# A slot table with 64-byte rows, semaphores in place of GpSimd's drains, and an earlier load of the context values

## The chip, the cores and the metric

The kernel runs on one core of one Trainium2 chip. The metric is the device time of one execution in microseconds (us); lower is better. The engines are TensorE (PE, with its weight loads PEld), VectorE (DVE), ScalarE (ACT), GpSimd (POOL) and SyncE (SP). SP, ACT and POOL also issue transfers.

## The reference

The input x is 16 batches of 256 tokens with 256 features. Four layers are added to it one after the other, each on the layer-normed x: a correlation attention, a feed-forward net with quantized operands, a sliding-window attention over a context, and a mixture of experts. The change touches the last two.

```python
x = x + _L0_xattn_ref(_layernorm(x), ctx_1024, ctx_1024, ...)      # correlation attention
x = x + _L0_ffn_ref(_layernorm(x), w_gate, w_up, w_down)            # FP4 feed-forward
x = x + _L1_xattn_ref(_layernorm(x), ctx_1024, ctx_1024)            # 16 heads of 16, window of 128
x = x + _L1_ffn_ref(_layernorm(x), router_weight, w1, w2)           # 8 experts, each token goes to 2

def _L1_ffn_ref(hidden_states, router_weight, w1, w2):
    probs = jax.nn.softmax(x @ router_weight, axis=-1)
    _, topk_idx = jax.lax.top_k(probs, 2)
    local_probs = probs * jax.nn.one_hot(topk_idx, 8).sum(axis=1)
    y1, y2 = jnp.split(jnp.einsum('th,ehf->tef', x, w1), 2, axis=-1)
    o = jnp.einsum('tef,efh->teh', jax.nn.silu(y1) * y2, w2)
    return jnp.einsum('teh,te->th', o, local_probs)
```

## The kernel before

The program is a row of stages. Each stage is a block in which every engine runs its own list; a block ends when all engines have come to its end. They are `stage_weights` (to about 21 us), `stage_correlate`, `stage_lags`, `stage_mix_ffn`, `stage_window_attention` (from about 614 us to 1217 us) and `stage_experts` (to the end).

**The slot table.** Tokens are sorted by expert through `table`, a DRAM tensor with 264 x 128 rows of one int32: eight experts with room for all 4,096 tokens each, and one tile of spare rows per expert. Row s holds the number of the token that takes slot s. `stage_weights` fills it with dummy numbers: GpSimd writes the tile `unused` with an iota (L167), ACT stores it with one transfer of 66 rows of 2 KB (L186), stores two blank tiles, and waits for all three before it ends the stage (`k.blanked`). `stage_window_attention` scatters the real numbers into it. `stage_experts` reads 128 rows per job into a column of `k.tokens` (L1777) and gathers these tokens' rows of `x3n`.

**The window attention** runs 16 steps, one per batch n, each with G = 8 groups g of two heads. Per group, PE computes scores, DVE takes the row maxima (L1384), PE computes the transposed scores into c_ps_t (L1596), ACT takes the exponential (L1347), GpSimd cuts the window's two triangles (L1163, L1165) and PE, two groups later, multiplies by the values (L1609). DVE brings the maxima of eight heads to c_mT; GpSimd then issues three transfers from it to c_qst (`pool_max`, L1102), at g = 0 for the second half of the heads and at g = 5 for the first half of the next batch. PE needs them at g = 4 and at g = 0 (`m_in`).

GpSimd's list in a step also has, in code order: the copy of the context values from cv to c_va (`pool_values`, L1156, g = 2), the scales of the layer norm of batch n - 1 (`pool_scale`, L1179 to L1185, g = 3), in even steps the running count per expert of the pair of batches before (`pool_count`, L1193 and L1196, g = 1), in odd steps the slots (`pool_slots`, L1206 to L1209, g = 1), and from step 5 on two scatters at g = 4 and two at g = 7 (`pool_scatter`, L1215; each writes 128 rows of the table). Inside scale, count and slots every instruction depends on the one before, and a `pool.drain()` stands between them. `pool_slots` also waits until the scatters of the pair before have landed (semaphore `scattered`).

After the last step the list goes on without the loop: four scatters, a count, slots, four scatters, a scale, four scatters, and then twice count, slots and four scatters. PE, DVE and ACT do the last batch's output, norm, router and ranking between them. At the end GpSimd waits for all scatters.

**SP's list** in step n (`sp_step`): store the split q of batch n + 2, load cv of batch n + 1, wait for PE's fourth group, load the first half of the stacks c_kst and c_qst of batch n + 2, store x3, x3n and every second step the router's probabilities (L1095, 512 pieces of 32 bytes, one in each row of x3n), wait for PE's eighth group, load the second half of the stacks. cv has one buffer, so its load waits until `pool_values` has copied the batch before (`va_ready`).

Of the kernel before, what the change touches and what calls it, by code (L numbers as in the profile page):

```python
# [17 lines left out]
I32 = mybir.dt.int32  # L18
# [26 lines left out]
WIDE = D + EXPERTS  # L45

# [69 lines left out]
def stage_weights(nc, k, w, x3n, table, out):  # L116


    with ExitStack() as ctx:
# [7 lines left out]
        unused = sb("unused", [ROWS // 4, 4, P], I32)  # L127
# [5 lines left out]
        with nc.Block() as block:  # L133
# [15 lines left out]
            def _(pool):  # L149
# [814 lines left out]
def stage_window_attention(nc, k, ctx_in, k_parts, q_parts, w1, w2, router, x3n, table, out):  # L964
# [12 lines left out]
    with ExitStack() as ctx:  # L977
# [32 lines left out]
        token = sb("r_token", [P, 2 * TT], I32)  # L1010
# [15 lines left out]
         counted, ranked, picked_ready, slots_ready, scattered, wr_loaded, out_stored, p_stored, summed, v_taken) = (  # L1026
            sem("r_" + n) for n in (
                "moments", "scaled", "normed", "turned", "xT_out", "l_done", "l_out", "shifted", "exped", "p_ready", "chosen",
                "counted", "ranked", "picked", "slots", "scattered", "wr_loaded", "out_stored", "p_stored", "summed", "v_taken"))
# [49 lines left out]

        def sp_store_x3(sp, n):  # L1080
# [23 lines left out]
        def sp_step(sp, n, i, p):  # L1104
            if has(n + 2):
                sp_store_q(sp, n + 2)
            if has(n + 1):
                sp.wait_ge(va_ready, n + 1)
                sp.sem_inc(seen, 1)
                sp.dma_start(cv[:], tok(ctx_in, n + 1)).then_inc(ld_cv, 16)  # L1110
            if has(n + 2):
# [3 lines left out]
                sp_stack_q(sp, n + 2, p, 0)  # L1115
            if earlier(n, 1):
# [11 lines left out]
        with nc.Block() as block:  # L1128
            @block.sync
            def _(sp):  # L1130
# [43 lines left out]
            def pool_scale(pool, n, p):  # L1174
# [4 lines left out]
                nc.gpsimd.tensor_scalar(spread3[:], moments[:, :, 1], EPS, None, ALU.add)  # L1179
                pool.drain()  # L1180
                nc.gpsimd.tensor_tensor(rstd3[:, p], spread3[:], k.neghalf[:, 0:TT], ALU.pow)
                pool.drain()
                nc.gpsimd.tensor_tensor(spread3[:], moments[:, :, 0], rstd3[:, p], ALU.mult)
# [3 lines left out]
            def pool_count(pool, ready, read, t0, t1):  # L1187
# [4 lines left out]
                if t0 == 0:  # L1192
                    nc.gpsimd.tensor_copy(k.count[:, 0], k.count[:, 2 * TT])  # L1193
                    pool.drain()
                for t in range(t0, t1):
                    m = nc.gpsimd.tensor_tensor(k.count[:, t + 1], k.count[:, t], chosen[:, t], ALU.add)  # L1196
                    if t < t1 - 1:
                        pool.drain()
                m.then_inc(counted, 1)

            def pool_slots(pool, j, ready, landed, t0, t1):
# [5 lines left out]
                nc.gpsimd.tensor_tensor(places[:, 0, t0:t1], both_slots[:, t0:t1], places[:, 1, t0:t1], ALU.subtract)  # L1207
                pool.drain()
                nc.gpsimd.tensor_copy(slot[:, :, t0:t1], places[:, :, t0:t1]).then_inc(slots_ready, 1)  # L1209

            def pool_scatter(pool, t, ready):
                pool.wait_ge(slots_ready, ready)
                pool.sem_inc(taken, 1)
                for c in range(2):
                    pool.indirect_dma_start(table, bass.IndirectOffsetOnAxis(ap=slot[:, c, t:t + 1], axis=0),  # L1215
                                            token[:, t:t + 1], None).then_inc(scattered, 16)

            @block.gpsimd
            def _(pool):
# [17 lines left out]
                def step(n, i, p):  # L1237
                    for g in range(G):
# [11 lines left out]
                        if g == 1 and p == 0 and earlier(n, 4):  # L1250
                            pool_count(pool, i - 1, i - 2, 0, 2 * TT)
# [7 lines left out]
                pool.wait_ge(k.blanked, 48)  # L1259
# [791 lines left out]
```

## Time and profile before

| | us |
|---|---|
| median of 3 runs | 1572.2 (1568.86 to 6253.36) |
| profiled execution, its own time | 1575.28 |
| its span | 1573.6 |
| PE busy | 1159.2 (74% of the span) |
| DVE busy | 803.5 (51%) |
| GpSimd busy | 763.4 (49%) |
| ACT busy | 439.9 (28%) |

The profile is one execution. An engine's busy time leaves out register, semaphore and transfer-issuing instructions. The chain that ended last is only a few pieces long in this profile and says nothing on the stages before the last, so the stages are read from stretches of time, from waits by line, and from instructions in order of time. "PEclk" is the granted clock of TensorE as a share of the full 2.4 GHz. A wait put down to "issue" has no releaser that the profile shows.

### The profile page before, as it was taken

How to read it: one execution, taken by the hardware profiler on the slowest of the kernel's cores; microseconds unless marked ns; L12 is line 12 of the kernel's file. 1: busy time of each engine (PE TensorE's matmuls, PEld its weight loads, DVE VectorE, ACT ScalarE, POOL GpSimd, SP SyncE). 2: the span in 40 equal slices, each digit the busy share in tenths (PEclk: the TensorE clock that was granted, in tenths of full speed). 3: DMA queues.
4: the chain of work that ended last, by engine and by line, in shares of the span. 5: the costliest groups of instructions: out<-in, count | busy, mean ns of one | idle time of the engine just before them, and what ended most of it. 6: DMA issues, size and time to landing. Idle time of an engine off the chain costs nothing. (4 is left out here: it accounts for less than half of the span.)

```text
span 1573.6 us, 24210 instructions
## 1 busy us (share of the span) xinstructions
PE 1159.2 (74%) x6053; PEld 791.5 (50%) x6054; DVE 803.5 (51%) x1891; ACT 439.9 (28%) x820; POOL 763.4 (49%) x995
## 2 busy tenths in 40 slices
PE   4886238999999963899577776867100899999994
PEld 4775125666666641555344444544100676666663
DVE  2664836888888853677455555454101222222221
ACT  1443012222222211555233433324000222222221
POOL 1565314666666641556445464546321455555553
PEclk8998668999999985999787888788555899999997
DMA  5565121111110003456575757552000344333332
GB/s 165 189 215 190 54 68 34 41 40 40 40 40 20 0 24 101 113 143 153 84 100 83 120 75 112 89 93 63 7 7 1 49 56 60 54 57 58 56 59 34
DMA packets 107204, 117.42 MB, mean 75 GB/s; under 512 B 28508, under 2 KB 90973, under 8 KB 107151
## 3 DMA queue, kind: packets, MB, share of 16 engines
q1 hardware_dynamic: 78690, 74.75, 23.0%
q0 software_dynamic: 22848, 32.99, 10.2%
q10 hardware_dynamic: 5613, 9.05, 2.3%
q8 instruction: 24, 0.39, 0.1%
q14 instruction: 29, 0.24, 0.1%
HBM read 78.13 MB, written 38.22 MB: 74 GB/s over the span
## 5 line engine op out<-in xcount | busy, mean ns | idle before, releaser
L1384 DVE TENSOR_REDUCE c_negmax<-c_ps_s 128x2 f32<-128x512 f32 x256 | 165.3, 684 | 142.5 <-PE c_ps_s L1584 142.2
L1347 ACT ACTIVATE c_probs<-c_ps_t 128x1024 f32<-128x1024 f32 x128 | 130.8, 1022 | 200.8 <-PE c_ps_t L1596 200.3
L1910 PE MATMUL e_ps_h<-w,e_xT 128*128 x568 | 184.1, 468 | 1.5 <-ACT e_xT L1816 1.5
L1794 POOL DMA_INDIRECT out_dram<-e_y,e_row x71 | 112.0, 1578 | 130.8 <-DMA out_dram<-e_y,e_row 109.1
L922 PE MATMUL f_ps_h<-guT,b_qT 128*128 128x352 f32 x512 | 164.3, 476 | 3.8 <-ACT b_qT L769 3.7
L1596 PE MATMUL c_ps_t<-c_qst,c_kst 99*128 99x256 bf16 x512 | 91.1, 308 | 80.7 <-DMA c_qst<-c_mT 79.9
L1609 PE MATMUL c_ps_o<-c_probs,c_va 128*32 128x256 f32 x1024 | 129.5, 391 | 28.1 <-POOL c_probs L1165 28.0
L1910 PEld LDWEIGHTS e_ps_h<-w,e_xT 128*128 128x128 f32 x568 | 103.3, 192 | 49.6 <-issue 4.0
L922 PEld LDWEIGHTS f_ps_h<-guT,b_qT 128*128 128x128 f32 x512 | 98.0, 196 | 58.6 <-issue 10.6
L1582 PE MATMUL c_ps_s<-c_kst,c_qst 96*128 96x256 bf16 x512 | 109.3, 307 | 6.3 <-DVE c_negmax L1384 3.4
L933 PE MATMUL f_ps_d<-dnT,f_hqT 128*128 128x256 f32 (+1 forms) x384 | 97.3, 396 | 17.7 <-DVE x L840 15.8
L1927 PE MATMUL e_ps_y<-w,e_gT 128*128 (+1 forms) x426 | 104.9, 382 | 5.1 <-DVE e_y L1851 5.1
L1596 PEld LDWEIGHTS c_ps_t<-c_qst,c_kst 99*128 99x128 bf16 x512 | 47.7, 107 | 120.6 <-issue 65.9
L1163 POOL TENSOR_SCALAR_AFFINE_SELECT c_probs<-c_probs 128x256 f32<-128x256 f32 x128 | 53.4, 417 | 107.9 <-ACT c_probs L1347 103.5
L1787 POOL DMA_INDIRECT e_x<-x3n,e_idx x71 | 69.7, 981 | 53.9 <-DVE e_idx L1857 40.1
L933 PEld LDWEIGHTS f_ps_d<-dnT,f_hqT 128*128 128x128 f32 (+1 forms) x384 | 70.2, 192 | 44.4 <-issue 29.6
L1609 PEld LDWEIGHTS c_ps_o<-c_probs,c_va 128*32 128x32 f32 x1024 | 47.1, 110 | 82.8 <-POOL c_probs L1165 43.3
L725 POOL TENSOR_TENSOR f_tmp<-f_val,f_unit 128x704 f32<-128x704 f32 x32 | 53.6, 1675 | 69.0 <-DVE f_unit L620 69.0
L1927 PEld LDWEIGHTS e_ps_y<-w,e_gT 128*128 128x128 f32 (+1 forms) x426 | 75.9, 191 | 13.2 <-issue 5.6
L1584 PE MATMUL c_ps_s<-mask,identb 128*128 128x256 bf16 x256 | 78.4, 306 | 0.0
L1215 POOL DMA_INDIRECT table<-r_token,r_slot x64 | 64.9, 1014 | 18.6 <-issue 13.1
L1850 DVE COPY e_row<-tokens 128x1 int32 (+1 forms) x71 | 10.9, 154 | 120.6 <-DMA out_dram<-e_y,e_row 117.1
(284 smaller groups left out, 2168.8 us busy)
## 6 DMA issues: line engine op xcount, KB each, us to landing
k_parts<-a_kp POOLq DMA_DIRECT2D x16, 384.0 KB, 3.0
c_kst<-k_parts SPq DMA_DIRECT2D x32, 192.0 KB
q_parts<-c_qp SPq DMA_DIRECT2D x16, 384.0 KB, 13.8
c_qst<-q_parts SPq DMA_DIRECT2D x32, 192.0 KB
w<-in_L_ffn_w_dram ACTq DMA_DIRECT2D x8, 704.0 KB, 6.4
a_x<-in_x_dram SPq DMA_DIRECT2D x16, 256.0 KB, 3.6
a_ctx<-in_ctx_dram SPq DMA_DIRECT2D x16, 256.0 KB, 4.4
a_ck<-in_ctx_heads_dram SPq DMA_DIRECT2D x16, 256.0 KB, 3.3
```

The source lines that it names most:

```text
L922: a = nc.tensor.matmul(ps_h[:, q, 0:HALF], qT[:, p, t, c], k.guT[:, c, q * HALF:(q + 1) * HALF], start=(c == 0), stop=(c == CH - 1))
L933: a = nc.tensor.matmul(ps_d[:, 0:D], hqT[0:w_, f], k.dnT[0:w_, f], start=(f == 0), stop=(f == FCH - 1))
L1347: nc.scalar.activation(probs[:, g % 4], ps_t[:].rearrange("p h (t s) -> p h t s", t=TT), ACT.Exp).then_inc(exp_done, 1)
L1384: nc.vector.tensor_reduce(negmax[:, h], ps_s[:, j].rearrange("p (t s) -> p t s", t=TT), X, ALU.max, negate=True).then_inc(max_done, 1)
L1582: nc.tensor.matmul(ps_s[:, j, t * S:(t + 1) * S], qst[0:KS, p, h, t * P:(t + 1) * P], kst[0:KS, p, h], start=(t == 0), stop=False, skip_gr ...
L1584: m = nc.tensor.matmul(ps_s[:, j, P:P + S], k.identb[:], k.mask[:].rearrange("p a t -> p (a t)"), start=False, stop=True, skip_group_check ...
L1596: m = nc.tensor.matmul(ps_t[:, j, t * S:(t + 1) * S], kst[0:KM, p, h, t * P:(t + 1) * P], qst[0:KM, p, h], start=(t == 0), stop=(t == TT - ...
L1609: m = nc.tensor.matmul(ps_o[q:q + 32, h // 4], va[:, p, t, h], probs[:, g % 4, j, t], start=(t == 0), stop=(t == TT - 1), tile_position=(0 ...
L1787: pool.indirect_dma_start(xb[:, p], None, x3n, bass.IndirectOffsetOnAxis(ap=idx[:, p:p + 1], axis=0)).then_inc(ld[p], 16)
L1794: pool.indirect_dma_start(out, bass.IndirectOffsetOnAxis(ap=row[:, p:p + 1], axis=0), yt[:, p], None, compute_op=ALU.add).then_inc(added, 16)
L1910: m = nc.tensor.matmul(ps_h[:, p, q, 0:EF], xT[:, p, c], w1[:, bass.ds(off + (c * 2 * EF + q * EF), EF)], start=(c == 0), stop=(c == CH - 1))
L1927: m = nc.tensor.matmul(ps_y[:, 0:D], gT[0:r, c], w2[0:r, bass.ds(off + c * D, D)], start=(c == 0), stop=(c == ECH - 1))
```

## The change

1. The table's rows become 64 bytes: LINE = 16 equal int32. `unused`, `numbers`, `token` and `k.tokens` get a last dimension of 16; the scatter writes 16 numbers per row; the expert stage takes the first of 16. ACT fills the table with four transfers in place of one, each with pieces of 64 bytes, and waits for six transfers.
2. In `pool_scale`, `pool_count` and `pool_slots` the drains are replaced by semaphores that each instruction raises and the next waits for.
3. The load of cv for batch n + 2 is issued in step n behind the first half of the stacks, in place of the load for batch n + 1 ahead of them. The load for batch 1 is issued before the loop.
4. The first four scatters behind the loop move into the last step, two at g = 3 and two at g = 6.

```diff
+LINE = 16
@@ stage_weights
-        unused = sb("unused", [ROWS // 4, 4, P], I32)
+        unused = sb("unused", [P, ROWS // 4, LINE], I32)
-                nc.gpsimd.iota(unused[:], [[0, 4], [1, P]], base=B * S, channel_multiplier=0).then_inc(blanks, 1)
+                nc.gpsimd.iota(unused[:], [[0, ROWS // 4], [0, LINE]], base=B * S, channel_multiplier=1).then_inc(blanks, 1)
-                nc.gpsimd.iota(k.numbers[:], [[P, NT]], base=0, channel_multiplier=1).then_inc(ids, 1)
+                nc.gpsimd.iota(k.numbers[:], [[P, NT], [0, LINE]], base=0, channel_multiplier=1).then_inc(ids, 1)
-                act.dma_start(table.rearrange("(q a) o -> q (a o)", q=ROWS // 4), unused[:].rearrange("q a p -> q (a p)")).then_inc(k.blanked, 16)
+                for q in range(4):
+                    rows = table[q * (ROWS // 4) * P:(q + 1) * (ROWS // 4) * P]
+                    act.dma_start(rows.rearrange("(a p) o -> p a o", p=P), unused[:]).then_inc(k.blanked, 16)
-                act.wait_ge(k.blanked, 48)
+                act.wait_ge(k.blanked, 16 * 6)
@@ stage_window_attention
+        def sp_load_values(sp, n):
+            sp.wait_ge(va_ready, n)
+            sp.sem_inc(seen, 1)
+            sp.dma_start(cv[:], tok(ctx_in, n)).then_inc(ld_cv, 16)
@@ sp_step
-            if has(n + 1):
-                sp.wait_ge(va_ready, n + 1)
-                sp.sem_inc(seen, 1)
-                sp.dma_start(cv[:], tok(ctx_in, n + 1)).then_inc(ld_cv, 16)
             if has(n + 2):
                 sp.wait_ge(st_done, G * n + 4)
                 sp.sem_inc(seen, 1)
                 sp_stack_k(sp, n + 2, p, 0)
                 sp_stack_q(sp, n + 2, p, 0)
+                sp_load_values(sp, n + 2)
@@ pool_scale
-                nc.gpsimd.tensor_scalar(spread3[:], moments[:, :, 1], EPS, None, ALU.add)
-                pool.drain()
+                nc.gpsimd.tensor_scalar(spread3[:], moments[:, :, 1], EPS, None, ALU.add).then_inc(scale_step, 1)
+                pool.wait_ge(scale_step, n * 3 + 1)
...
@@ pool_count
                 for t in range(t0, t1):
-                    m = nc.gpsimd.tensor_tensor(k.count[:, t + 1], k.count[:, t], chosen[:, t], ALU.add)
-                    if t < t1 - 1:
-                        pool.drain()
-                m.then_inc(counted, 1)
+                    pool.wait_ge(count_step, j * (2 * TT + 1) + t + 1)
+                    nc.gpsimd.tensor_tensor(k.count[:, t + 1], k.count[:, t], chosen[:, t], ALU.add).then_inc(count_step, 1)
+                pool.wait_ge(count_step, j * (2 * TT + 1) + t1 + 1)
+                pool.sem_inc(counted, 1)
@@ pool_slots
-                nc.gpsimd.tensor_tensor(places[:, 0, t0:t1], both_slots[:, t0:t1], places[:, 1, t0:t1], ALU.subtract)
-                pool.drain()
+                nc.gpsimd.tensor_tensor(places[:, 0, t0:t1], both_slots[:, t0:t1], places[:, 1, t0:t1], ALU.subtract).then_inc(slot_step, 1)
+                pool.wait_ge(slot_step, ready)
+                pool.sem_inc(taken, 1)
@@ pool_scatter
-                                            token[:, t:t + 1], None).then_inc(scattered, 16)
+                                            token[:, t], None).then_inc(scattered, 16)
@@ gpsimd, step
                             if g in (4, 7):
                                 pool_scatter(pool, g // 5, i - 1)
+                            if not has(n + 1) and g in (3, 6):
+                                pool_scatter(pool, TT + g // 5, i - 1)
...
                 last = B // 2 - 1
-                pool_scatter(pool, TT, last - 1)
-                pool_scatter(pool, TT + 1, last - 1)
@@ stage_experts
-                        sp.dma_start(k.tokens[:, bass.ds(n, 1)], table[bass.ds(first, P)]).then_inc(listed[p], 16)
+                        sp.dma_start(k.tokens[:, bass.ds(n, 1)].rearrange("p j o -> p (j o)"), table[bass.ds(first, P)]).then_inc(listed[p], 16)
-                    nc.vector.tensor_copy(idx[:, p:p + 1], k.tokens[:, bass.ds(n, 1)]).then_inc(idx_ready, 1)
+                    nc.vector.tensor_copy(idx[:, p:p + 1], k.tokens[:, bass.ds(n, 1), 0]).then_inc(idx_ready, 1)
@@ xattn_ffn
-    table = scratch("table", (ROWS * P, 1), I32)
+    table = scratch("table", (ROWS * P, LINE), I32)
```

## Rows read from the trace of the kernel before

**Rows 1.** Busy time in stretches: start:end, length, engines' busy us, PEclk, DMA share, GB/s.
```profile
649.59:740.41 90.82, 80.60 (x688) 50.79 (x686) 65.76 (x154) 51.19 (x67) 50.36 (x117) 1.00 0.58 145
739.39:1103.68 364.29, 265.15 (x1850) 167.14 (x1848) 186.75 (x440) 135.71 (x171) 183.23 (x387) 0.82 0.58 94
1120.00:1200.00 80.00, 9.95 (x42) 8.91 (x42) 12.64 (x57) 2.12 (x5) 19.50 (x38) 0.50 0.03 7
```

**Rows 2.** Busy time in single steps of the attention loop, engines PE, PEld, DVE, ACT, POOL.
```profile
676.10:696.70 20.60, 19.99 (x175) 12.56 (x173) 15.60 (x35) 12.78 (x17) 12.38 (x28) 1.00 0.50 121
696.70:721.50 24.80, 20.52 (x174) 13.07 (x173) 18.44 (x47) 12.89 (x18) 12.54 (x29) 1.00 0.66 171
721.50:742.40 20.90, 20.50 (x178) 13.03 (x176) 16.41 (x38) 12.82 (x17) 13.04 (x34) 1.00 0.53 121
...
887.75:923.50 35.75, 26.66 (x173) 16.23 (x172) 21.00 (x46) 13.14 (x17) 17.43 (x35) 0.79 0.66 117
```

**Rows 3.** Waits of PE, 560 to 755 us, then 755 to 1105: us, times, longest.
```profile
PE c_ps_t L1596 <- DMA c_qst<-c_mT: 3.6, 3, 1.3
...
PE c_ps_t L1596 <- DMA c_qst<-c_mT: 76.3, 13, 10.9
```

**Rows 4.** Instructions in order of time at one wait: start, us, engine, line, operation.
```profile
760.64 1.65 POOL L1102 DMA_DIRECT2D c_qst<-c_mT  x3
...
777.02 1.04 PE L1596 MATMUL c_ps_t<-c_qst,c_kst 99*128 99x256 bf16 x4 [10.94 <-DMA c_qst<-c_mT]
```

**Rows 5.** In order of time: the last scatter and the next stage's first transfer.
```profile
1199.94 0.96 POOL L1215 DMA_INDIRECT table<-r_token,r_slot  x1 [0.31 <-issue]
...
1216.98 0.37 SPq L1777 DMA_DIRECT2D tokens<-table  x1
```

**Rows 6.** Stretches after the last scatter; the last two columns are DMA share and GB/s.
```profile
1201.50:1202.00 0.50, 0.00 (x0) 0.00 (x0) 0.00 (x0) 0.00 (x0) 0.00 (x0) 0.50 0.05 1
...
1202.00:1216.00 14.00, 0.00 (x0) 0.00 (x0) 0.00 (x0) 0.00 (x0) 0.00 (x0) 0.50 0.00 0
```

**Rows 7.** GpSimd by line, 1105 to 1216 us: busy, mean ns | idle before, releaser.
```profile
L1215 POOL DMA_INDIRECT table<-r_token,r_slot x20 | 19.4, 972 | 7.9 <-issue 5.1 <-POOL r_slot L1209 2.5 <-DVE r_chosen L1451 0.3
L1196 POOL TENSOR_TENSOR count<-count,r_chosen 128x8 f32<-128x8 f32 x8 | 1.6, 202 | 45.0 <-issue 44.4
L1181 POOL TENSOR_TENSOR r_rstd<-r_spread,neghalf 128x2 f32<-128x2 f32 x1 | 0.7, 725 | 12.0 <-issue 12.0
```

**Rows 8.** A prob store's issue (in order of time), and stretches while another moves.
```profile
729.85 0.40 SPq L1095 DMA_DIRECT2D x3n<-r_prob  x1
...
1101.00:1101.25 0.25, 0.10 (x2) 0.10 (x4) 0.00 (x0) 0.25 (x1) 0.25 (x2) 1.00 0.48 28
1101.25:1101.50 0.25, 0.25 (x4) 0.15 (x6) 0.00 (x0) 0.15 (x1) 0.25 (x2) 1.00 0.61 40
```

**Rows 9.** Transfers by line: count, median us from issue to landing.
```profile
out_dram<-e_y,e_row POOLq DMA_INDIRECT x71, 3.8
```

**Rows 10.** The weights stage in order of time: GpSimd, ACT's issue, ACT after the stage.
```profile
1.96 0.28 POOL L154 TENSOR_SCALAR_AFFINE_SELECT ident<-zeros 128x128 f32<-128x128 f32 x1 [0.25 <-POOL zeros L151]
3.81 0.57 POOL L167 IOTA unused<- 66x512 int32 x1
4.68 0.61 ACTq L186 DMA_DIRECT2D table<-unused  x1
21.32 1.28 ACT L368 ACT_TABLE_LOAD   x1 [21.32 <-PEq L133]
```

**Rows 11.** The context values in one step, in order of time.
```profile
752.52 1.26 SPq L1077 DMA_DIRECT2D c_qst<-q_parts  x3
753.32 0.61 POOL L1156 COPY c_va<-c_cv 128x512 f32<-128x512 f32 x1 [2.46 <-DMA c_cv<-in_ctx_dram]
764.82 7.23 SPq L1110 DMA_DIRECT2D c_cv<-in_ctx_dram  x1
```

**Rows 12.** Stretches with the weight loads, and with a store of 1 KB rows.
```profile
7.00:14.50 7.50, 4.01 (x12) 3.42 (x13) 1.92 (x7) 0.00 (x0) 0.00 (x0) 1.00 0.93 302
...
1139.00:1139.50 0.50, 0.00 (x0) 0.00 (x0) 0.35 (x5) 0.00 (x0) 0.24 (x2) 0.50 0.98 350
```

More of the change, by code:

```diff
@@ L1009, in stage_window_attention @@
         slot = sb("r_slot", [P, 2, 2 * TT], I32)
-        token = sb("r_token", [P, 2 * TT], I32)
+        token = sb("r_token", [P, 2 * TT, LINE], I32)
         ps_s = psum("c_ps_s", [P, 2, 512])
@@ L1025, in stage_window_attention @@
         (x3_moments, x3_scaled, x3_normed, x3_turned, x3T_out, l_done, l_out, shifted, exped, p_ready, chosen_ready,
-         counted, ranked, picked_ready, slots_ready, scattered, wr_loaded, out_stored, p_stored, summed, v_taken) = (
+         counted, ranked, picked_ready, slots_ready, scattered, wr_loaded, out_stored, p_stored, summed, v_taken, scale_step,
+         count_step, slot_step) = (
             sem("r_" + n) for n in (
                 "moments", "scaled", "normed", "turned", "xT_out", "l_done", "l_out", "shifted", "exped", "p_ready", "chosen",
-                "counted", "ranked", "picked", "slots", "scattered", "wr_loaded", "out_stored", "p_stored", "summed", "v_taken"))
+                "counted", "ranked", "picked", "slots", "scattered", "wr_loaded", "out_stored", "p_stored", "summed", "v_taken", "scale_step",
+                "count_step", "slot_step"))
         x3_stored = [sem("r_x3_stored0"), sem("r_x3_stored1")]
@@ L1178, in pool_scale, with pool_count @@
                 pool.sem_inc(taken, 1)
-                nc.gpsimd.tensor_scalar(spread3[:], moments[:, :, 1], EPS, None, ALU.add)
-                pool.drain()
-                nc.gpsimd.tensor_tensor(rstd3[:, p], spread3[:], k.neghalf[:, 0:TT], ALU.pow)
-                pool.drain()
-                nc.gpsimd.tensor_tensor(spread3[:], moments[:, :, 0], rstd3[:, p], ALU.mult)
-                pool.drain()
+                nc.gpsimd.tensor_scalar(spread3[:], moments[:, :, 1], EPS, None, ALU.add).then_inc(scale_step, 1)
+                pool.wait_ge(scale_step, n * 3 + 1)
+                nc.gpsimd.tensor_tensor(rstd3[:, p], spread3[:], k.neghalf[:, 0:TT], ALU.pow).then_inc(scale_step, 1)
+                pool.wait_ge(scale_step, n * 3 + 2)
+                nc.gpsimd.tensor_tensor(spread3[:], moments[:, :, 0], rstd3[:, p], ALU.mult).then_inc(scale_step, 1)
+                pool.wait_ge(scale_step, n * 3 + 3)
+                pool.sem_inc(taken, 1)
                 nc.gpsimd.tensor_scalar(shift3[:, p], spread3[:], -1.0, None, ALU.mult).then_inc(x3_scaled, 1)
-            def pool_count(pool, ready, read, t0, t1):
+            def pool_count(pool, j, ready, read, t0, t1):
                 pool.wait_ge(chosen_ready, ready)
@@ L1192, in pool_count @@
                 if t0 == 0:
-                    nc.gpsimd.tensor_copy(k.count[:, 0], k.count[:, 2 * TT])
-                    pool.drain()
+                    nc.gpsimd.tensor_copy(k.count[:, 0], k.count[:, 2 * TT]).then_inc(count_step, 1)
                 for t in range(t0, t1):
-                    m = nc.gpsimd.tensor_tensor(k.count[:, t + 1], k.count[:, t], chosen[:, t], ALU.add)
-                    if t < t1 - 1:
-                        pool.drain()
-                m.then_inc(counted, 1)
+                    pool.wait_ge(count_step, j * (2 * TT + 1) + t + 1)
+                    nc.gpsimd.tensor_tensor(k.count[:, t + 1], k.count[:, t], chosen[:, t], ALU.add).then_inc(count_step, 1)
+                pool.wait_ge(count_step, j * (2 * TT + 1) + t1 + 1)
+                pool.sem_inc(counted, 1)
             def pool_slots(pool, j, ready, landed, t0, t1):
@@ L1206, in pool_slots @@
                 nc.gpsimd.tensor_copy(token[:, t0:t1], k.numbers[:, bass.ds(j * (2 * TT) + t0, t1 - t0)])
-                nc.gpsimd.tensor_tensor(places[:, 0, t0:t1], both_slots[:, t0:t1], places[:, 1, t0:t1], ALU.subtract)
-                pool.drain()
+                nc.gpsimd.tensor_tensor(places[:, 0, t0:t1], both_slots[:, t0:t1], places[:, 1, t0:t1], ALU.subtract).then_inc(slot_step, 1)
+                pool.wait_ge(slot_step, ready)
+                pool.sem_inc(taken, 1)
                 nc.gpsimd.tensor_copy(slot[:, :, t0:t1], places[:, :, t0:t1]).then_inc(slots_ready, 1)
@@ L1271, in _ @@
                 for t in range(0, 2 * TT, TT):
-                    pool_count(pool, last + 1 + t // TT, last + t // TT, t, t + TT)
+                    pool_count(pool, last, last + 1 + t // TT, last + t // TT, t, t + TT)
                     pool_slots(pool, last, last + 1 + t // TT, last * (4 * TT * 16), t, t + TT)
@@ L1849, in y_evac @@
                     after(dve, added, n * 16 - 16)
-                    nc.vector.tensor_copy(row[:, p:p + 1], k.tokens[:, bass.ds(n, 1)])
+                    nc.vector.tensor_copy(row[:, p:p + 1], k.tokens[:, bass.ds(n, 1), 0])
                     nc.vector.tensor_copy(yt[:, p], ps_y[:, 0:D]).then_inc(y_out, 1)
@@ L1981, in xattn_ffn @@
         k.shift = sb("shift_x", [P, NT])
-        k.numbers = sb("numbers", [P, NT], I32)
+        k.numbers = sb("numbers", [P, NT, LINE], I32)
         k.earlier = sb("earlier", [P, EXPERTS, EXPERTS])
@@ L1988, in xattn_ffn @@
         k.job_row = sb("job_row", [1, JOBS + 1], I32)
-        k.tokens = sb("tokens", [P, JOBS + 1], I32)
+        k.tokens = sb("tokens", [P, JOBS + 1, LINE], I32)
         k.blanked = sem("blanked")
```

7 lines of the change are left out of this document (4 added, 3 removed).

## The prediction

> **What bounds the kernel now.** I began with the busy time by stretch, because the change touches three stages that have nothing to do with one another [rows 1]. The reader should see two things there. The first four full steps of the attention loop take 90.8 us, 22.7 each, at a granted clock of 1.00; the next eleven, in which the slot table is scattered, take 364.3, which is 33.1 each, at 0.82. The work of the tensor engine per step is about the same; the steps grew by 10.4 us, 115 us in all. And the 80 us after the loop hold 10 us of tensor work at clock 0.50: there a serial chain runs, and GpSimd is in every link.
>
> Next I read steps one by one [rows 2]. Without scatters they alternate between 20.6 to 20.9 and 24.8. In the short ones TensorE is busy for practically the whole step, so about 20.6 us is the floor while PE keeps its full clock. With scatters one took 35.8 at 0.79.
>
> The waits of TensorE say where the difference comes from [rows 3]: on c_qst<-c_mT, the three small transfers of the row maxima, PE waited 3.6 us before the scatters began and 76.3 us after. One such wait in order of time [rows 4]: GpSimd issues the maxima at 760.6, right behind two scatters, and they let PE go only at 777.0. So a transfer issued behind a scatter isn't seen as complete until the scatter has landed, and a scatter lands late.
>
> How late, the end of the stage shows. The last of four scatters is issued at 1199.9, and the first transfer of the next stage, which waits for all of them, at 1217.0 [rows 5]. The DMA engines move the last packets by 1202.0 and then do nothing for 14 us [rows 6]. The packets aren't slow; their writes are. Four scatters, issued 1.27 us apart from 1196.1 on, land at about 1216, with under 1 us for the stage's end: 4.8 us each.
>
> The same lateness appears as idle GpSimd before count L1196 and r_rstd L1181 [rows 7]: 44.4 and 12.0 us behind nothing but a drain. A drain there waits for the scatters too. In the tail these 56.4 us are wholly on the path, since PE idles.
>
> **The change, part by part.** The sum is made against the profiled run's own 1575.3 us, 3.1 above the median of 1572.2.
>
> *Rows of 64 bytes.* With 4-byte rows the tokens of one expert in a tile sit in neighbouring slots, so many writes of a scatter hit the same few bytes of HBM. I take it that this conflict makes the landing slow. The trace has a small write without it: 512 pieces of 32 bytes, 1056 bytes apart, stored in the step from 721.5 to 742.4 [rows 2, 8]. That step took 20.9 us and held nothing up. How a 64-byte scatter lands was not seen. The bounds: each scatter holds up the next by 4.8 us, as now; or it lands like the expert stage's scatter of 128 separate rows of 1 KB with an add, 3.8 us from issue [rows 9], with several in flight, so that four end some 3 us after the last is issued. I take the second: a row that no other write touches is what both have in common.
>
> A rule speaks against this part. The Trainium skill, DMA: Bandwidth & Descriptors, section Specifications, says that below 512 bytes the DMA does a read-modify-write. By it 64 bytes would be as bad as 4, and the sum would be that of the first rival below; the unharmed step with 32-byte pieces does not agree with it as the cause.
>
> *In the loop*, scatters and maxima then cost only GpSimd's time. Per step that is 16.7 us busy [rows 1], two groups of three maxima at 1.6 [rows 4], four gaps of 0.3 behind scatters [rows 5], and about 0.8 for new semaphore waits (a wait of GpSimd on itself costs 0.25 [rows 10]; three to five a step, with nothing set against them for the drains): 21.9 us. That is above PE's 20.6, with jitter between the two, so I take 23 a step. Eleven steps: 253 against 364.3, **111 us less**. Bounds: 20.6 a step (138 less), and 26.1, today's long step plus the 1.3 by which GpSimd's work passes PE's (77 less).
>
> *Values half a batch sooner.* Every other step GpSimd waits for cv at the third group. Now the load is issued at 764.8, at the end of a step, for a copy early in the next; it would be issued after the first half of the q stack, at about 753.8 [rows 11]. The 11 us won are more than the 2.5 of the wait seen there. SP now waits there for the copy of values, at 753.3, which comes before SP gets through its previous wait, so the stores of x3, x3n, prob and the second half of the stacks behind it aren't delayed. Long steps fall from 24.8 to 21 twice in the first four: **7 us less**; in later steps it is contained in the 23. At the worst it gives 0.
>
> *The tail.* Four drain waits go, 56.4 us, for four or five hops of 0.25 each: 55 less. What is late next is the chain through PE, DVE and the scatters' issue, which already stands between the drains. Four scatters move into the last step, 4 x 1.27 = 5 less here [rows 5], of which 3 return since that step gets no other relief on GpSimd. The end, 16 us after the last scatter was done issuing, falls to 4 (landing and barrier): 12 less. **69 less**; 60 if the landing of 32-byte prob rows or of the scatter before pool_slots shows up.
>
> *Blanking the table.* Before, 66 rows of 2 KB; now 264 x 128 = 33,792 rows of 64 bytes, 2,112 per DMA engine, and the activation engine waits for them before the weights stage may end. Nothing covers more than the stage's 21.3 us [rows 10]. The 512 rows of 32 bytes took (0.48 + 0.61) x 0.25 x 16 = 4.4 engine-us, 8.5 ns each, within half a microsecond [rows 8], 15.6 ns per row and engine. A 1 KB packet goes at 350 GB/s over 16 engines, 47 ns [rows 12]. Those are my bounds; 64 bytes is nearest the 32-byte row and the run is long, so I take 20 ns: 42 us. The iota that fills the source doubles from 0.57 [rows 10], so packets start at about 7; the engines are 93% busy with weights until 14.5 [rows 12], some 8 us; landing 2. The stage ends at 59 instead of 21: **38 us more** (14 at 8.5 ns, 95 at 47).
>
> *The rest*: wider numbers, token and tokens tiles add tenths of a microsecond on GpSimd, beside the blanking or inside the 23. The job list reads 64 instead of 4 bytes for each of the same 128 rows, issued ahead of use: nothing, unless reading delays the first gather, under 1 us.
>
> Sum: 38 - 111 - 7 - 69 = -149; 1575.3 - 149 = 1426, and 1423 from the median. I say 1425.
>
> **Rivals.**
> *1. Landing stays slow.* If it is the count of small writes and not their sharing of bytes, steps stay at 33 us. Without drains the tail is then limited by landing: eight scatters in the last step need 38 us and the step has some 25, leaving 13, and sixteen more 77, so the end comes near 1195 instead of 1217. 1575 + 38 - 7 - 22 = 1584: no change. For it: all scatters land at one even rate, 4.8 us. Against: the unharmed step with small pieces.
> *2. Blanking decides (the slower side).* 187 us gained elsewhere are eaten at 187 / 2,112 = 89 ns per row and engine, and 2% are lost at 104. At the scatter's rate of 4.8 us for 128 rows, were that a limit of HBM on every small write, blanking alone takes 33,792 x 37.5 ns = 1267 us, and the kernel over 2600. For it: nothing in the trace writes small rows for long. Against: 8.5 to 15.6 ns for 32 bytes.
> *3. GpSimd takes the wait's place.* 21.9 us of its own work a step against PE's 20.6, with cuts late: 26.1 a step, 34 more than forecast, and blanking at 35 ns another 32: about 1491. For it: the two loads differ by 1.3 us only. Against: PE takes the cut tiles two groups late, so GpSimd may fall behind in one group and catch up in the next.
>
> **How the numbers follow.** Forecast as summed 0.60, its own range 1385 to 1480; rival 3, or a landing only halved (half of the 10.4 us a step comes back, 57 more: 1482), 0.20, 1480 to 1520; rival 1 0.11, around 1584, of which 0.02 with dear blanking beyond 1604; rival 2 0.09, from 1604 up. To hold eight in ten the range is 1385 to 1520. A measurement of this kernel tells about 2%, 31 us, from no change. Faster 0.80; same 0.09; slower 0.11.
>
> **What would show it.** Right: steps of 21 to 24 us from the sixth on at a clock near 1.00; PE's wait on c_qst<-c_mT a few us; idle before the count adds and the rstd power in the tail under 0.5 us each; under 5 us from the last scatter to the first tokens load; the first load of x at about 60 us instead of 21.7. Wrong: maxima still landing 10 us and more after a scatter (rival 1); the weights stage beyond 100 us (rival 2); cuts that PE waits for in every group at a full clock (rival 3).

## The result, and the profile after

The changed kernel takes 1391.1 us (median of four runs, 1389.84 to 1395.8); the kernel before took 1570.5 beside it. One of the four runs of the kernel before took 6253.4 us and is left out of the ratio. The ratio is 0.8873, 95% interval [0.8838, 0.8909]: 11% faster, inside the forecast's range of 1385 to 1520, near its low end and 34 us below the 1425 that was named. The profiled execution took 1395.8 us, its span 1394.2, at a mean granted clock of 0.911 in place of 0.866.

Stretches of the profile after: the four steps before the scatters, the eleven with them, two single ones of these, and the tail from the last step's output to the first load of the token lists (start:end, length, busy us of PE, PEld, DVE, ACT, POOL, granted clock, DMA share, GB/s).

```profile
668.21:753.22 85.01, 79.77 (x684) 49.75 (x684) 65.26 (x152) 51.10 (x65) 51.24 (x117) 1.00 0.63 155
753.22:993.36 240.14, 220.42 (x1850) 137.86 (x1850) 178.67 (x440) 134.54 (x171) 190.57 (x391) 0.99 0.56 143
...
775.16:796.76 21.60, 21.32 (x177) 13.15 (x178) 16.78 (x46) 12.74 (x16) 17.77 (x38) 1.00 0.61 138
796.76:818.38 21.62, 20.06 (x173) 12.73 (x174) 18.31 (x42) 12.86 (x17) 17.21 (x36) 1.00 0.69 181
...
993.36:1035.97 42.61, 9.95 (x42) 8.90 (x42) 13.90 (x60) 3.14 (x6) 21.73 (x40) 0.50 0.07 17
```

Beside [rows 1] and [rows 2] the reader should see that the same 1850 matmuls of the eleven steps lie in 240.1 us instead of 364.3, 21.8 a step, at a clock of 0.99. TensorE is busy 220.4 us of them; before it was 265.2. Of the 124.2 us won, 44.7 are thus the matmuls themselves, which ran at 0.82 before, and 79.4 are idle time.

TensorE's longest waits in these eleven steps of the kernel after (us, times, longest), against [rows 3]:

```profile
PE c_ps_o L1619 <- POOL c_probs L1174: 9.7, 8, 2.5
PE c_ps_t L1606 <- DMA c_qst<-c_mT: 7.0, 12, 1.0
```

The wait for the row maxima fell from 76.3 us, up to 10.9 at a time, to 7.0, up to 1.0. What replaced it at the top is GpSimd's cuts, 9.7 us. GpSimd is busy 190.6 of the 240.1 us and idle for 49.6.

The weights stage of the kernel after, in order of time (start, us, engine, line), and its stretch from 20 to 36 us; [rows 10] has ACT_TABLE_LOAD, the next stage's first instruction on ACT, at 21.32:

```profile
5.36 24.04 ACTq L189 DMA_DIRECT2D table<-unused  x4
29.43 6.23 ACTq L190 DMA_DIRECT2D x3n<-blank  x1
38.68 1.28 ACT L371 ACT_TABLE_LOAD   x1 [38.68 <-PEq L134]
...
20.00:36.00 16.00, 0.00 (x0) 0.00 (x0) 0.47 (x2) 0.00 (x0) 0.00 (x0) 0.53 0.80 86
```

The stage became 17.4 us longer. In the 16 us shown the 64-byte rows move practically alone, at 86 GB/s.

GpSimd in the tail of the kernel after, by line, and the end of the stage in order of time, against [rows 7] and [rows 5]:

```profile
L1206 POOL TENSOR_TENSOR count<-count,r_chosen 128x8 f32<-128x8 f32 x8 | 1.6, 201 | 0.6
L1190 POOL TENSOR_TENSOR r_rstd<-r_spread,neghalf 128x2 f32<-128x2 f32 x1 | 0.7, 723 | 0.1
...
1028.36 0.96 POOL L1225 DMA_INDIRECT table<-r_token,r_slot  x1 [0.30 <-issue]
...
1035.97 0.38 SPq L1787 DMA_DIRECT2D tokens<-table  x1
```

The 56.4 us before these two lines are gone, and the next stage starts 7.6 us after the last scatter's issue, not 17.0.

### The profile page after: what moved, and what is told of

Read it like the earlier page. It is cut to its first block and busy times, and to the rows that moved or that the text cites. A ratio compares the mean times of both kernels' runs of the same rounds, so it can differ in the third digit from the quotient of the medians.

```text
span 1394.2 us, 24186 instructions
## 1 busy us (share of the span) xinstructions
PE 1117.1 (80%) x6053; PEld 762.3 (55%) x6054; DVE 792.1 (57%) x1891; ACT 438.5 (31%) x820; POOL 769.1 (55%) x995
## 3 DMA queue, kind: packets, MB, share of 16 engines
q1 hardware_dynamic: 78690, 75.31, 20.9%
## 5 line engine op out<-in xcount | busy, mean ns | idle before, releaser
L1394 DVE TENSOR_REDUCE c_negmax<-c_ps_s 128x2 f32<-128x512 f32 x256 | 164.4, 682 | 44.7 <-PE c_ps_s L1594 44.1
L1357 ACT ACTIVATE c_probs<-c_ps_t 128x1024 f32<-128x1024 f32 x128 | 131.1, 1024 | 106.3 <-PE c_ps_t L1606 105.1
L1619 PE MATMUL c_ps_o<-c_probs,c_va 128*32 128x256 f32 x1024 | 122.1, 385 | 11.7 <-POOL c_probs L1174 11.7
L1592 PE MATMUL c_ps_s<-c_kst,c_qst 96*128 96x256 bf16 x512 | 98.8, 285 | 7.7 <-DVE c_negmax L1394 4.1
L1797 POOL DMA_INDIRECT e_x<-x3n,e_idx x71 | 69.7, 981 | 43.2 <-DVE e_idx L1867 29.5
L1606 PE MATMUL c_ps_t<-c_qst,c_kst 99*128 99x256 bf16 x512 | 79.1, 277 | 11.5 <-DMA c_qst<-c_mT 9.8
L1937 PEld LDWEIGHTS e_ps_y<-w,e_gT 128*128 128x128 f32 (+1 forms) x426 | 76.4, 193 | 12.1 <-issue 4.3
L1860 DVE COPY e_row<-tokens 128x1 int32 (+1 forms) x71 | 10.9, 154 | 125.0 <-DMA out_dram<-e_y,e_row 121.6
L1874 DVE COPY e_gate<-e_x 128x1 f32 x71 | 10.9, 154 | 116.1 <-PE e_ps_x L1909 116.1
L1838 ACT ACTIVATE e_sg<-e_ps_h 128x352 f32<-128x352 f32 x71 | 32.9, 464 | 131.9 <-PE e_ps_h L1920 131.9
```

What stands on the lines that cost most here:

```text
L1357: nc.scalar.activation(probs[:, g % 4], ps_t[:].rearrange("p h (t s) -> p h t s", t=TT), ACT.Exp).then_inc(exp_done, 1)
L1394: nc.vector.tensor_reduce(negmax[:, h], ps_s[:, j].rearrange("p (t s) -> p t s", t=TT), X, ALU.max, negate=True).then_inc(max_done, 1)
L1592: nc.tensor.matmul(ps_s[:, j, t * S:(t + 1) * S], qst[0:KS, p, h, t * P:(t + 1) * P], kst[0:KS, p, h], start=(t == 0), stop=False, skip_gr ...
L1606: m = nc.tensor.matmul(ps_t[:, j, t * S:(t + 1) * S], kst[0:KM, p, h, t * P:(t + 1) * P], qst[0:KM, p, h], start=(t == 0), stop=(t == TT - ...
L1619: m = nc.tensor.matmul(ps_o[q:q + 32, h // 4], va[:, p, t, h], probs[:, g % 4, j, t], start=(t == 0), stop=(t == TT - 1), tile_position=(0 ...
L1797: pool.indirect_dma_start(xb[:, p], None, x3n, bass.IndirectOffsetOnAxis(ap=idx[:, p:p + 1], axis=0)).then_inc(ld[p], 16)
```

## The experiments

Each row is one profile, in us: when the first load of x is issued (the end of the weights stage), steps 1 to 4, steps 5 to 15, the tail; then the median of the runs and its ratio to the kernel before in the same runs, with the interval (the kernel before took 1560.2 to 1570.5 there; its row is the one beside the kernel after).

| kernel | x load | 1 to 4 | 5 to 15 | tail | median | ratio |
|---|---|---|---|---|---|---|
| before | 21.7 | 90.8 | 364.3 | 113.3 | 1570.5 | 1 |
| after | 39.0 | 85.0 | 240.1 | 42.6 | 1391.1 | 0.887 [0.884, 0.891] |
| a: 64-byte rows alone | 39.0 | 90.2 | 287.9 | 49.8 | 1451.8 | 0.929 [0.925, 0.933] |
| b: all but the rows | 26.2 | 84.1 | 361.9 | 83.3 | 1535.5 | 0.981 [0.977, 0.986] |
| c: after, with drains | 38.8 | 85.2 | 277.6 | 44.6 | 1426.2 | 0.913 [0.910, 0.917] |
| d: after, values late | 39.1 | 88.5 | 290.8 | 41.8 | 1445.3 | 0.926 [0.923, 0.930] |
| e: after, 32-byte rows | 38.2 | 84.6 | 238.4 | 42.6 | 1389.1 | 0.888 [0.884, 0.893] |
| f: after, 4 bytes written | 39.2 | 84.1 | 239.2 | 43.0 | 1391.1 | 0.891 [0.886, 0.895] |
| g: after, long blanking | 22.5 | 84.4 | 237.7 | 42.6 | 1370.9 | 0.879 [0.875, 0.882] |
| h: after, stalls of 3.9 | 39.1 | 85.0 | 276.3 | 41.7 | 1426.3 | 0.913 [0.908, 0.918] |
| j: after, stalls of 1.5 | 39.1 | 84.9 | 258.6 | 42.4 | 1410.6 | 0.900 [0.896, 0.904] |
| i: after, scatters back | 39.1 | 84.5 | 232.7 | 47.7 | 1390.1 | 0.888 [0.884, 0.892] |
| k: g, copy on ACT | 22.5 | 84.8 | 240.5 | 41.9 | 1373.4 | 0.879 [0.876, 0.883] |

**The rows, alone and left out.** Kernel a is the kernel before with part 1 of the change only; kernel b is the kernel after with 4-byte rows and the old blanking.

```diff
 a, on the kernel before:
+LINE = 16
-    table = scratch("table", (ROWS * P, 1), I32)
+    table = scratch("table", (ROWS * P, LINE), I32)
...
 b, on the kernel after:
-LINE = 16
+LINE = 1
...
```

> The kernel before with only the 64-byte rows (and their blanking); drains, the load of the values and the four scatters behind the loop stay as they were. Theory of the prediction (scatters land late because of the narrow rows, and everything else waits for the landing): steps with scatters fall from 33.1 to about 24 us (100 less), the four drains in the tail fall from 56 to some 14 us (42 less) since they wait for a landing of about 3.5 us, the stage's end gives 9, blanking costs 17: about 1440. Rival (the drains themselves are what costs, and the row size does nothing): about 1590, the blanking on top of the time before.

> The changed kernel with rows of 4 bytes again, blanked with 2 KB rows as before; semaphores for drains, the earlier load and the moved scatters stay. Theory of the prediction: steps with scatters stay near 33 us, the tail is limited by the landing of the scatters, some 20 us shorter than before, the first four steps 6 us shorter: about 1540. Rival (drains): the tail falls by 70 and the steps by some us, under 1470.

The loop and the tail of a, and its GpSimd in the tail by line:

```profile
756.58:1044.43 287.85, 243.81 (x1850) 151.60 (x1850) 186.13 (x440) 134.84 (x170) 186.21 (x387) 0.91 0.47 120
...
1044.43:1094.19 49.76, 9.95 (x42) 8.91 (x42) 13.89 (x60) 3.14 (x6) 25.64 (x44) 0.54 0.06 15
...
L1199 POOL TENSOR_TENSOR count<-count,r_chosen 128x8 f32<-128x8 f32 x8 | 1.6, 204 | 4.6 <-issue 4.1
L1184 POOL TENSOR_TENSOR r_rstd<-r_spread,neghalf 128x2 f32<-128x2 f32 x1 | 0.7, 724 | 1.1 <-issue 1.1
```

The loop and the tail of b; TensorE's wait for the maxima in its loop; GpSimd's longest wait in its tail:

```profile
734.23:1096.08 361.85, 257.58 (x1850) 163.69 (x1850) 178.55 (x440) 135.95 (x170) 188.75 (x391) 0.79 0.54 94
...
1096.08:1179.42 83.34, 9.94 (x42) 8.90 (x42) 14.00 (x60) 3.14 (x6) 21.60 (x40) 0.50 0.03 7
...
PE c_ps_t L1604 <- DMA c_qst<-c_mT: 96.3, 14, 16.0
...
POOL r_token L1213 <- DMA table<-r_token,r_slot: 31.0, 3, 16.6
```

The rows bring 76.4 of the loop's 124.2 us by themselves and 63.5 of the tail's 70.7, though a still has all its drains. The theory's 1440 for a and 1540 for b came within 12 and 5 us of the times. Look at the two lines of a: GpSimd idles 5.2 us before them in the tail, where it idled 56.4 [rows 7]. So in the tail the drains were not the cost; the scatters behind which they stood were. Kernel b shows it from the other side. It has no drains in these chains, and the same time comes back under another name: `pool_slots` waits 31.0 us until the scatters of the pair before have landed. In b's loop 2.4 us are won. (Its weights stage ended 4.5 us later than before. Of these, 4.2 lie in three groups of TensorE's own matmuls, L242, L250 and L253, which take 9.1 us in b, where they took 4.8 before; why stays open.)

**Width or distance.** Kernel e has rows of 32 bytes. Kernel f keeps a row every 64 bytes, but a scatter writes only 4 of them, so its writes are as small and as many as before, and only their distance differs. (The expert stage reads the first number of a row alone.)

```diff
 e:
-LINE = 16
+LINE = 8
 f:
-nc.gpsimd.tensor_copy(slot[:, :, t0:t1], places[:, :, t0:t1])...
+nc.gpsimd.tensor_scalar(slot[:, :, t0:t1], places[:, :, t0:t1], float(LINE), None, ALU.mult)...
-pool.indirect_dma_start(table, ..., token[:, t], None)
+pool.indirect_dma_start(table.rearrange("r (o a) -> (r o) a", a=1), ..., token[:, t, 0:1], None)
```

> The changed kernel with rows of 32 bytes (8 numbers) in place of 64. Theory of shared bytes (a scatter lands late because up to 16 of its writes go to the same 64 bytes): now at most 2 share them, the landing grows by well under 1 us, 1380 to 1400. Rival (any write narrower than 64 bytes is slow by itself): landing as slow as with 4 bytes, about 1555. The blanking has as many rows of half the bytes: the weights stage ends at about 39 us as now if a row has a fixed price, at about 30 if bytes count.

> The changed kernel with rows 64 bytes apart as now, but each scatter writes only the first 4 bytes of a row (the slots are multiplied by 16). Theory of shared bytes: no two writes meet in one row, so about 1391 as now. Rival (narrow writes are slow by themselves): the late landings come back with the dear blanking on top, about 1555.

TensorE's wait for the maxima in the loop of f:

```profile
PE c_ps_t L1606 <- DMA c_qst<-c_mT: 6.6, 12, 1.2
```

Writes of 4 bytes cost 96.3 us of this wait where they lie next to each other and 6.6 where they lie 64 bytes apart. So it is the distance, not the width. What goes on between neighbouring writes (the same bytes written one after the other, or all of them going to one small part of the memory) is not shown. The Trainium skill (DMA: Bandwidth & Descriptors, section Specifications) has the DMA do a read-modify-write below 512 bytes; f, at 0.891 against 0.887 with 64-byte writes, shows that writes of 4 bytes cost no more here than writes of 64. 32 bytes of distance are enough (e); less was not tried.

The blanking of e, in order of time, and its stretch from 20 to 34 us, behind which the blank tiles move too:

```profile
4.92 22.84 ACTq L189 DMA_DIRECT2D table<-unused  x4
...
37.82 1.28 ACT L371 ACT_TABLE_LOAD   x1 [37.82 <-PEq L134]
...
20.00:34.00 14.00, 1.92 (x8) 1.08 (x7) 1.02 (x2) 0.00 (x0) 0.00 (x0) 0.64 1.43 43
```

Half the bytes ended 0.9 us sooner. At 86 GB/s in 64-byte rows an engine of 16 needs 64 x 16 / 86 = 11.9 ns a row, at 43 GB/s in 32-byte rows 32 x 16 / 43 = 11.9 as well. The price is one per piece. (The DMA share above 1 in this row is not read here.)

**Blanking in long pieces.** Kernel g lays the source out so that 32,768 of the 33,792 rows go in 128 contiguous runs of 16 KB; the last 1,024 stay single.

```diff
-unused = sb("unused", [P, ROWS // 4, LINE], I32)
+unused = sb("unused", [P, ROWS, LINE], I32)
...
+act.dma_start(table[0:2 * P * P].rearrange("(p a) o -> p (a o)", p=P), unused[:, 0:2 * P].rearrange("p a o -> p (a o)")).then_inc(k.blanked, 16)
+act.dma_start(table[2 * P * P:].rearrange("(a p) o -> p a o", p=P), unused[:, 2 * P:]).then_inc(k.blanked, 16)
```

> The changed kernel with the same table blanked by pieces of 16 KB (32,768 rows) and only 1,024 rows in pieces of 64 bytes; GpSimd's iota for the source is 4,224 in place of 1,056 elements long. If the blanking costs by the number of pieces, the weights stage ends at 22 to 24 us in place of 38.7: about 1376. If it costs by its bytes, there is no gain: 1391; if the longer iota decides, the stage ends at 26 or later.

The weights stage of g in order of time, and its eleven steps:

```profile
8.74 0.40 ACTq L188 DMA_DIRECT2D table<-unused  x1
9.17 0.47 ACTq L189 DMA_DIRECT2D table<-unused  x1
...
22.16 1.28 ACT L371 ACT_TABLE_LOAD   x1 [22.16 <-PEq L134]
...
734.38:972.09 237.71, 218.19 (x1850) 136.66 (x1850) 178.53 (x440) 134.53 (x170) 190.82 (x391) 1.00 0.57 144
```

The stage ends 16.5 us sooner, 0.8 us behind the kernel before, and the whole takes 1370.9: 20 us less than the changed kernel, and the lowest median here. Nearly all that the blanking cost is thus its pieces.

**Drains back, values late.** Kernel c is the kernel after with the drains of `pool_scale`, `pool_count` and `pool_slots`; kernel d with the load of cv at its old place in SP's list.

```diff
 c (one of six places):
-...ALU.subtract).then_inc(slot_step, 1)
-pool.wait_ge(slot_step, ready)
+...ALU.subtract)
+pool.drain()
 d:
+            if has(n + 1):
+                sp_load_values(sp, n + 1)
             if has(n + 2):
...
-                sp_load_values(sp, n + 2)
...
```

> The changed kernel with the drains in scale, count and slots put back in place of the semaphores. Theory of the prediction: with quick landings a drain costs some 3 us where transfers are under way, so 12 in the tail and up to 1 per step: 1405 to 1416. Rival (the drains are the main part): 1440 and more.

> The changed kernel with the context values loaded at the old place (batch n + 1, ahead of the first half of the stacks). If the wait for the values still decides every other step, seven steps grow by 3.5 us: about 1416. If the wait was only exposed in the steps without scatters, or the faster landing has shortened it, 3 to 6 us: 1394 to 1397.

The loop of c, and its largest drain wait there:

```profile
748.92:1026.49 277.57, 243.85 (x1850) 154.90 (x1850) 180.66 (x440) 135.82 (x170) 191.28 (x391) 0.90 0.48 123
...
POOL r_slot L1218 <- issue: 20.3, 6, 3.9
```

The loop of d, a pair of its steps, and the wait that opens the pair:

```profile
750.83:1041.67 290.84, 244.81 (x1850) 153.62 (x1850) 186.65 (x440) 135.12 (x170) 189.03 (x392) 0.91 0.47 119
...
803.69:829.52 25.83, 21.04 (x172) 12.77 (x170) 20.88 (x49) 12.87 (x18) 17.05 (x35) 1.00 0.70 170
829.52:857.26 27.74, 24.46 (x177) 16.14 (x178) 15.47 (x35) 12.85 (x16) 17.37 (x38) 0.82 0.34 87
...
816.81 0.61 POOL L1165 COPY c_va<-c_cv 128x512 f32<-128x512 f32 x1 [4.14 <-DMA c_cv<-in_ctx_dram]
```

Both expectations were too small: 10 us and more for c, about 30 for d. In the loop each part is worth far more than its own stall: c idles some 25 us at drains (20.3 here, 5.2 at the counts) and its loop grows by 37.4; d waits 21.8 us for cv and its loop grows by 50.7. And they do not add: the loop of kernel a, which has both the drains and the late values, is 47.7 us longer, or 53.0 if one allows for the moved scatters, which a lacks and which cost the last step 5.3 (kernel i, below). The two apart make 88.1. The pair of steps shows where the rest goes. The wait of 4.14 us makes the first step 25.8 us long; in the second the matmuls take 24.5 us in place of 20.6, at a clock of 0.82.

**Stalls made to measure.** Is it the late load, or any stall of GpSimd? Kernels h and j leave the load early, and GpSimd repeats the copy of the values five or two times more in each of the odd steps from 5 to 13.

```diff
+for r in range(again):   # 5 in h, 2 in j
+    nc.gpsimd.tensor_copy(va[:, p, :, :, 0:HD], cv[:]...).then_inc(again_step, 1)
+    pool.wait_ge(again_step, past + r + 1)
+    pool.sem_inc(taken, 1)
 nc.gpsimd.tensor_copy(va[:, p, :, :, 0:HD], cv[:]...).then_inc(va_ready, 1)
```

> The changed kernel, but GpSimd repeats its copy of the context values five more times (each with a semaphore behind it, about 0.85 us) in each of the five odd steps from 5 to 13: some 4.2 us of GpSimd's time where the kernel with the late load of the values waited 4.1 us for them. Theory (GpSimd's list of 21.6 us a step has no room, so a stall of GpSimd is paid in full, and once more as TensorE's granted clock falls in the step behind it): 5 x 4.2 = 21 to 5 x 9.5 = 47 us more, 1412 to 1438, the steps in pairs of about 26 and 25 us with a clock under 1.00 in some. Rival (it is the late load itself that costs, by where it stands among SP's transfers; GpSimd's 2.5 us of waits a step swallow half of a stall): at most 5 x 1.7 = 9 us more, 1391 to 1400, all steps at 1.00.

> The same with two more copies, about 1.7 us of GpSimd's time in each of the five odd steps. Theory (no room): 5 x 1.7 = 8.5 us more at least, 1400, up to 1410 with the clock. Rival (room of 2.5 us a step): no change, 1391.

The loop of h, and one of its pairs of steps:

```profile
750.26:1026.60 276.34, 242.43 (x1850) 151.34 (x1850) 185.49 (x440) 135.61 (x171) 206.06 (x417) 0.92 0.49 124
...
798.97:823.77 24.80, 21.10 (x172) 12.76 (x172) 20.51 (x49) 12.87 (x17) 20.49 (x40) 1.00 0.67 184
823.77:848.77 25.00, 23.48 (x177) 15.68 (x178) 15.49 (x37) 13.04 (x17) 17.32 (x38) 0.86 0.38 87
```

The copies with their waits came to 3.9 us a step in h and 1.5 in j, 19.4 and 7.7 in all; the loops grew by 36.2 and 18.5. A stall of GpSimd at this place does it, then, without a late load, and over the loop it is paid about twice. In h TensorE is busy 242.4 us with the same 1850 matmuls, 22.0 more at a lower clock, and idle 14.2 more. In d it is 24.4 and 26.3. All pairs of d and h but the first look like the ones shown: a long step at 1.00, and behind it one at 0.81 to 0.86.

How the stall reaches TensorE can be read from its waits in the loop of h:

```profile
PE c_ps_o L1626 <- POOL c_probs L1178: 18.0, 18, 2.4
PE c_ps_t L1613 <- DMA c_qst<-c_mT: 13.6, 13, 2.6
```

In the kernel after they were 9.7 and 7.0. The cuts and the maxima, both GpSimd's, hold TensorE up for 14.9 us more, close to the 14.2 by which its idle time grew.

"About twice" is a mean. The first two pairs of steps of j:

```profile
754.67:777.06 22.39, 20.18 (x173) 12.96 (x174) 19.17 (x44) 12.97 (x17) 17.72 (x36) 1.00 0.63 178
777.06:797.84 20.78, 20.61 (x176) 13.18 (x176) 15.95 (x41) 12.75 (x17) 17.69 (x38) 1.00 0.58 134
797.84:822.30 24.46, 21.53 (x172) 13.06 (x172) 20.14 (x47) 12.86 (x17) 19.12 (x39) 0.97 0.71 180
822.30:847.68 25.38, 24.33 (x177) 15.83 (x178) 15.47 (x35) 12.86 (x16) 17.27 (x37) 0.83 0.36 94
```

The first pair takes 43.2 us, where the kernel after takes 43.5: it swallowed its stall of 1.5 us. The second takes 49.8 in place of 42.5. It and one other pair, the two with a step at 0.83, hold 14.8 of the 18.5 us; the other three cost 2.5 us or less each. What decides between the two outcomes was not tried.

**Less work on GpSimd.** Kernel k is g with the copy to c_va on ACT.

```diff
-                        if g == 2 and has(n + 1):
-                            pool_values(pool, n + 1, 1 - p)
+                        if g == 3 and has(n + 1):
+                            act_values(act, n + 1, 1 - p)   # nc.scalar.activation(..., ACT.Copy)
```

> The changed kernel with the table blanked in long pieces, and the copy of the context values from cv to c_va done by ACT behind its fourth exponential of a step instead of by GpSimd: 0.56 to 0.61 us less of GpSimd's time in each step. Theory (GpSimd's list of about 21.6 us sets the steps with scatters): 11 x 0.6 = 7 us less than the 1371 of the kernel with the long pieces alone, 1364, with steps of 21.0 in place of 21.6. Rival (steps are set by TensorE's 20.6 and by waits between the engines, and GpSimd has 2.5 us of waits in a step): no change, 1369 to 1373; a stall of ACT's exponentials by its 0.6 us of new work could make it 1375 to 1380.

No change (1373.4 against 1370.9, the intervals overlap), and the eleven steps take 240.5 instead of 237.7. GpSimd is busy 186.4 us there in place of 190.8, and it did not help; so its load is not what sets the undisturbed step. One reservation: ACT took over 0.6 us a step, and a loss there that eats the gain was not ruled out.

**The moved scatters.** Kernel i puts the first four scatters back behind the loop.

```diff
-                            if not has(n + 1) and g in (3, 6):
-                                pool_scatter(pool, TT + g // 5, i - 1)
...
+                pool_scatter(pool, TT, last - 1)
+                pool_scatter(pool, TT + 1, last - 1)
```

> The changed kernel with the first four scatters behind the loop again instead of in the last step. By the sum of the prediction they were worth 4 x 1.27 = 5 us in the tail, of which 3 came back as a longer last step: 1393 without the move. Rival: the last step of 22.7 us, in which TensorE waited 2.5 and 2.1 us for cuts behind a scatter, pays for all four, and the move is worth nothing or less: 1388 to 1391, with a last step of 19 to 20 us and 5 us more behind it.

The loop and the tail of i:

```profile
751.40:984.12 232.72, 218.22 (x1850) 136.11 (x1850) 179.08 (x440) 134.39 (x170) 187.00 (x387) 1.00 0.58 147
...
984.12:1031.80 47.68, 9.94 (x42) 8.90 (x42) 13.91 (x60) 3.14 (x6) 25.58 (x44) 0.52 0.06 16
```

The tail is 5.1 us longer and the loop 7.4 shorter, of which 5.3 in the last step (17.4 against 22.7). The whole time is the same: part 4 is worth nothing.

## Why the prediction came out as it did

Of the cases that it weighed, the one that it named came true. Its terms against the two profiles are:

| term | forecast | measured |
|---|---|---|
| blanking | +38 | +17.4 |
| up to the first step's output | 0 | +2.3 |
| steps 1 to 4 | -7 | -5.8 |
| steps 5 to 15 | -111 | -124.2 |
| tail | -69 | -70.7 |
| expert stage | 0 | +1.6 |
| sum | -149 | -179.4 |

**What bounds.** Confirmed. Late landing of the scatters held up the maxima and the drains; b keeps both symptoms, one of them under a new name.

**Why the landing is slow.** The prediction took it for writes that share bytes and set the step with 32-byte pieces [rows 8] against the rule on small transfers of the Trainium skill (DMA: Bandwidth & Descriptors, section Specifications). That choice carried the forecast, and f shows it. Rival 1 falls with it. Kernel b, without the long blanking, is its picture: a loop like the one before, and a tail 30 us shorter where the rival had 22.

**Blanking.** The term was mis-sized by 20.6 us, and most of it is the price: 20 ns a row and engine, taken between 8.5 and 47, is 11.9 in the trace, which makes 25 us of the 42. The 8 us in which the weight loads were to keep the rows out counted in part: at 86 GB/s the stretch from 20 to 36 us holds 21,500 rows, so 12,300 had moved before, beside the weights. They need 9.1 us at 11.9 ns and had some 14 since the issue at 5.4, so about 5 of the 8 were lost (an estimate). The 32-byte row of [rows 8], at 15.6 within half a microsecond, was near, and rounding it up for the longer run went the wrong way. Rival 2 needed 89 ns.

**The loop.** The steps take 21.8 us. The forecast added up GpSimd's list to 21.9 and put 1.1 of jitter on top. There is hardly any: nine of the eleven steps lie between 20.9 and 22.1 (the last two take 24.5 and 22.7), and the 13 us by which the term was too small are mostly that 1.1, eleven times. But that the list came so near is luck, for it counts the issues of the maxima twice. GpSimd by line in the eleven steps of the kernel before:

```profile
L1102 POOL DMA_DIRECT2D c_qst<-c_mT x63 | 34.0, 546 | 19.1 <-DVE c_mT L1402 19.0
```

The 387 instructions of GpSimd's busy time in [rows 1] come out only with these 63 and the 43 scatters: GpSimd's busy time does hold the transfers that it issues itself, other than the note under the profile before has it. The 16.7 us a step thus has the maxima in it already, and the two times 1.6 on top are too much. Without them the list is 18.7, below TensorE's 20.6, and the sum, and rival 3 with it, had no reason to go above 20.6. The runs agree: GpSimd is idle 4.5 us a step, TensorE is busy 20 to 21.3 us of a 21.6 us step, and k, with less on GpSimd, is no faster. The list was not the bound. The expectations of h, j and k took it over; what a stall costs was measured without it.

**The values.** This step failed, though its number stood. It booked 7 us for steps 1 to 4 (5.8 measured) and called the rest contained. In the loop with quick scatters the early load is worth 50.7 us (d), more than seven times the term. The 26.1 of rival 3 is what a step takes without it (290.8 / 11 = 26.4): that rival named the right price but the wrong place, GpSimd's work instead of a wait of GpSimd.

**The drains.** In the loop they were set at nothing; c shows 37.4 us. In the tail the sum of 69 was right and its reason was not: 55 were booked to the drains and 12 to the landing, while the rows alone give 63.5 (a) and the drains cost 2.0 there once the scatters land quickly (c, 44.6 against 42.6: 5.1 us of waits, of which 2.9 return at the end, below). In the tail the drains showed the wait; they did not make it.

**The end and the moved scatters.** From the last scatter to the next stage it takes 7.6 us, of which 6.6 behind the issue's end, where 4 were forecast. With drains (a, c) the 7.6 are 4.7, and why the versions with semaphores need 2.9 more was not tried. The moved scatters give 5.1 in the tail, as forecast, but the last step returns 5.3, not 3.

The misjudged parts hardly show in the total, because the forecast booked the loop as one sum for all of them. How they pay was measured: against the kernel before in the same runs the rows alone win 108 us (1560.2 to 1451.8), everything else alone 25 (1560.2 to 1535.5), both 179 (1570.5 to 1391.1). So 46 us come only with both.

## What to carry to other kernels

Where a transfer that moves little data lands late, look at whether its writes share neighbouring bytes before looking at the waits behind it: here removing the wait only moved the time, and spacing the writes removed it. When TensorE is nearly full in a loop and another engine prepares its tiles, price stalls of that engine at 1.5 to 2.4 times their length (c, h, d, j), once as the wait and once as the slower clock of TensorE in the step behind it. That is a mean over a loop, and expect parts of a change that each remove such stalls not to add up. Before adding up an engine's list, check by line what its busy time already holds. Padding rows for one transfer puts a price per piece on every other transfer that fills the same table; lay its source out so that it goes in long runs.

## What the runs showed of the hardware that was not expected

- Scatters of 128 writes of 4 bytes held TensorE up 96.3 us in eleven steps when the rows were 4 bytes apart, 6.6 when they were 64 bytes apart; rows of 32 bytes do as well as 64.
- Filling many small rows costs by the piece: 11.9 ns a row and engine at 64 bytes and at 32. ACT, which issued the four transfers of 8,448 rows, was itself held 24.0 us, and 22.8 with rows of half the size; two issues of the same table in g took 0.9 us.
- A drain on GpSimd waited for the scatters in flight: 56.4 us in the tail with slow scatters, 5.2 with quick ones, behind the same instructions.
- A stall of 1.5 us of GpSimd in every second step cost 3.7 on the mean, between nothing and 7.5; 11.2 of the 18.5 us of j were the same matmuls at a lower clock.
